# A bucket sort of 206,250 edges: two-slot rows in place of four-slot rows, with word rows, paired columns and contiguous rank sums

### Which function is being tuned?

```python
def _gat_conv(x, W, a_src, a_dst, b, src, dst):
    h = (x @ W).reshape(n, H, C_OUT)
    e = leaky_relu(e_src[src] + e_dst[dst], SLOPE)
    m = segment_max(e, dst, num_segments=n)
    ex = exp(e - m[dst])
    denom = segment_sum(ex, dst, num_segments=n)
    msg = h[src] * (ex / denom[dst])[:, :, None]
    out = segment_sum(msg, dst, num_segments=n)
...
x = x + 0.5 * gat(h, src, dst) + 0.5 * gat(h, dst, src)    # layer 0, both directions
x = x + complement_sum(h, src, dst)                        # layer 1, segment_sum(h[src], dst)
x = x + gat(h, src, dst)                                   # layer 2, over dst
x = x + edge_attention(h, edge_attr, edge_attr_n2, src)    # layer 3, segments over src
```

### What does the change do?

Rows have QS = 2 slots in place of 4. So a slice issues 32 scatters of 128 rows in place of 16, each row half as long, and NG by its formula goes from 464 to 456. The rows are declared as 32-bit words. The one-hot tiles and the payload are laid out with two columns side by side (62 columns as 31 pairs), so that the matmul of a column reads its operands at a step of 2 elements in place of 62. The product of the rank state and the one-hot goes to a tile of its own with the block index innermost, which the rank sum then reads contiguously. The payload product is one VectorE instruction per plane, and in the sort by `src` one plane (the number of the partition) is made by ScalarE. What the diff leaves out here: the initial fill of the rows with zeros as words, two more index tiles, the number's pieces (3 operations fewer, once), and `unpack` with the shapes of the new rows.

```diff
-QS = 4
+QS = 2
...
-        piece = sb("piece", [P, F, TC], BF16)
-        lanes_h = sb("lanes_h", [P, P, W], BF16)
+        piece = sb("piece", [P, FV, TC], BF16)
+        lanes_w = sb("lanes_w", [P, BK, W], BF16)
+        lanes_2 = sb("lanes_2", [P, P, 2], BF16)
...
+        ranked = sb("ranked", [P, W, BK])
...
-        row_hot = sb("row_hot", [P, P, W], BF16)
-        col_hot = sb("col_hot", [P, 64, W], BF16)
-        load = sb("load", [P, F, 64, W], BF16)
+        row_hot = sb("row_hot", [P, W // 2, P, 2], BF16)
+        col_hot = sb("col_hot", [P, W // 2, 64, 2], BF16)
+        load = sb("load", [P, W // 2, F, 64, 2], BF16)
...
-        send = sb("send", [P, 2, PQ, F, QS], BF16)
+        send = sb("send", [P, 2, PQ, RW // 2], I32)
...
+                        if numbered:
+                            pe.wait_ge(s_lanes, i * 2 + (h + 1))
                         pe.wait_ge(s_send, i * 2 + (h + 1))
                         for c in range(W):
-                            mm = pe.matmul(moved[:, h, 0:64 * F], row_hot[:, :, c], load[:, :, :, c],
+                            mm = pe.matmul(moved[:, h, 0:64 * F], row_hot[:, c // 2, :, c % 2], load[:, c // 2, :, :, c % 2],
...
+                    if numbered:
+                        act.wait_ge(s_col, i * 2 + (h + 1))
+                        nc.scalar.activation(load[:, :, FV, :, :].rearrange("p c q k -> p c (q k)"),
+                                             col_hot[:, :, :, :].rearrange("p c q k -> p c (q k)"), ACT.Copy,
+                                             scale=lane[:, 0:1]).then_inc(s_lanes, 1)
...
-                                send[:, h, t, :, :].rearrange("p f q -> p (f q)"), None).then_inc(s_scat[h], 16)
+                                send[:, h, t, :], None).then_inc(s_scat[h], 16)
...
-                    st.did(nc.vector.tensor_tensor(state_v, state_v, hot[:, :, :], ALU.mult))
+                    st.did(nc.vector.tensor_tensor(ranked[:, :, :].rearrange("p w b -> p b w"), state_v, hot[:, :, :], ALU.mult))
                     st.did(nc.vector.tensor_reduce(lift[:, :], above[:, :, :], AX.X, ALU.add))
                     st.wait()
-                    st.did(nc.vector.tensor_reduce(pos_f[:, :], state_v.rearrange("p b w -> p w b"), AX.X, ALU.add))
+                    st.did(nc.vector.tensor_reduce(pos_f[:, :], ranked[:, :, :], AX.X, ALU.add))
...
-                    st.did(nc.vector.tensor_tensor(col_hot[:, :, :], lanes_h[:, 0:64, :],
-                                                   pq[:, 1:2, :].to_broadcast([P, 64, W]), ALU.is_equal))
-                    st.did(nc.vector.tensor_tensor(row_hot[:, :, :], lanes_h[:, :, :],
-                                                   pq[:, 0:1, :].to_broadcast([P, P, W]), ALU.is_equal))
-                    st.wait()
-                    nc.vector.tensor_tensor(load[:, :, :, :], col_hot[:, :, :].unsqueeze(1).to_broadcast([P, F, 64, W]),
-                                            piece[:, :, bass.ds(i * (2 * W) + h * W, W)].unsqueeze(2).to_broadcast([P, F, 64, W]),
-                                            ALU.mult).then_inc(s_payload, 1)
+                    wide = [P, W // 2, P, 2]
+                    nc.vector.tensor_tensor(col_hot[:, :, :, :], lanes_2[:, 0:64, :].unsqueeze(1).to_broadcast([P, W // 2, 64, 2]),
+                                            pq[:, 1, :].rearrange("p (c k) -> p c k", k=2).unsqueeze(2).to_broadcast([P, W // 2, 64, 2]),
+                                            ALU.is_equal).then_inc(s_col, 1)
+                    st.did(nc.vector.tensor_tensor(row_hot[:, :, :, :], lanes_2[:, :, :].unsqueeze(1).to_broadcast(wide),
+                                                   pq[:, 0, :].rearrange("p (c k) -> p c k", k=2).unsqueeze(2).to_broadcast(wide),
+                                                   ALU.is_equal))
+                    dve.wait_ge(s_col, i * 2 + (h + 1))
+                    for f in range(FV):
+                        v = piece[:, f, bass.ds(i * (2 * W) + h * W, W)].rearrange("p (c k) -> p c k", k=2)
+                        mm = nc.vector.tensor_tensor(load[:, :, f, :, :], col_hot[:, :, :, :],
+                                                     v.unsqueeze(2).to_broadcast([P, W // 2, 64, 2]), ALU.mult)
+                        if f == FV - 1:
+                            mm.then_inc(s_payload, 1)
+                        else:
+                            st.did(mm)
...
-        target_quads = nc.dram_tensor("target_quads", (SLOTQ + NS * DUMP, 3 * QS), BF16).ap()
-        source_quads = nc.dram_tensor("source_quads", (SLOTQ + NS * DUMP, 5 * QS), BF16).ap()
+        target_quads = nc.dram_tensor("target_quads", (SLOTQ + NS * DUMP, 3 * QS // 2), I32).ap()
+        source_quads = nc.dram_tensor("source_quads", (SLOTQ + NS * DUMP, 5 * QS // 2), I32).ap()
```

More of the change, by code:

```diff
@@ L163, in bucket_edges @@
     RW = QS * F
+    FV = F - 1 if numbered else F
     with Phase(nc) as ctx:
@@ L168, in bucket_edges @@
         key_block = sb("key_block", [P, TC], BF16)
-        piece = sb("piece", [P, F, TC], BF16)
-        lanes_h = sb("lanes_h", [P, P, W], BF16)
+        piece = sb("piece", [P, FV, TC], BF16)
+        lanes_w = sb("lanes_w", [P, BK, W], BF16)
+        lanes_2 = sb("lanes_2", [P, P, 2], BF16)
+        lane_i, lane = sb("lane_i", [P, 1], I32), sb("lane", [P, 1])
         hot = sb("hot", [P, BK, W], BF16)
@@ L203, in bucket_edges @@
                                                       sem("places_ready"), sem("places_copied"))
+        s_col, s_lanes = sem("columns_ready"), sem("partitions_ready")
         s_past, s_init = sem("pool_past_wait"), sem("slots_emptied")
@@ L219, in _ @@
             def _(sp):
-                sp.dma_start(quads[0:SLOTQ, :].rearrange("(p g) f -> p (g f)", p=P).rearrange("p (r c) -> p r c", c=NG),
-                             const["zeros_h"][:, 0:NG].unsqueeze(1).to_broadcast([P, RW, NG])).then_inc(s_init, 16)
+                sp.dma_start(quads[0:SLOTQ, :].rearrange("(p g) f -> p (g f)", p=P).rearrange("p (r c) -> p r c", c=NG).bitcast(F32),
+                             const["zeros"][:, 0:NG].unsqueeze(1).to_broadcast([P, 2 * F, NG])).then_inc(s_init, 16)
                 sp.wait_ge(s_pad, 1)
@@ L231, in _ @@
                 nc.gpsimd.iota(dump_i[:, :], [[DUMP, NS]], base=SLOTQ, channel_multiplier=0).then_inc(s_numbered, 1)
-                nc.gpsimd.iota(number, [[1, TC]], base=0, channel_multiplier=TC).then_inc(s_numbered, 1)
+                nc.gpsimd.iota(number, [[1, TC]], base=0, channel_multiplier=0).then_inc(s_numbered, 1)
+                nc.gpsimd.iota(lane_i[:, :], [[0, 1]], base=0, channel_multiplier=1).then_inc(s_numbered, 1)
                 pool.wait_ge(s_init, 16)
@@ L275, in take @@
                     act.wait_ge(s_moved, i * 2 + (h + 2))
-                    nc.scalar.copy(send[:, h, :, :, :], moved[:, h, 0:64 * F].rearrange("p (f t q) -> p t f q", f=F, q=QS)
+                    nc.scalar.copy(send[:, h, :, :].bitcast(BF16).rearrange("p t (f q) -> p t f q", q=QS), moved[:, h, 0:64 * F].rearrange("p (f t q) -> p t f q", f=F, q=QS)
                                    ).then_inc(s_send, 1)
@@ L290, in _ @@
                 dve.sem_inc(s_pad, 1)
-                st.did(nc.vector.tensor_copy(lanes_h[:, :, :], const["lanes"][:, :].unsqueeze(2).to_broadcast([P, P, W])))
-                dve.wait_ge(s_numbered, 3)
+                st.did(nc.vector.tensor_copy(lanes_w[:, :, :], const["lanes"][:, 0:BK].unsqueeze(2).to_broadcast([P, BK, W])))
+                st.did(nc.vector.tensor_copy(lanes_2[:, :, :], const["lanes"][:, :].unsqueeze(2).to_broadcast([P, P, 2])))
+                dve.wait_ge(s_numbered, 4)
+                st.did(nc.vector.tensor_copy(lane[:, :], lane_i[:, :]))
                 st.did(nc.vector.tensor_copy(units[:, :], units_i[:, :]))
@@ L322, in _ @@
                     whole_number(bits, number, None, 3)
-                    whole_number(bits, bits, 255, None)
                     as_piece(3, bits)
-                    whole_number(bits, number, None, 11)
-                    as_piece(4, bits)
                 else:
@@ L334, in block_hot @@
                     return nc.vector.tensor_tensor(
-                        hot[:, :, :], lanes_h[:, 0:BK, :],
+                        hot[:, :, :], lanes_w[:, :, :],
                         key_block[:, bass.ds(i * (2 * W) + h * W, W)].unsqueeze(1).to_broadcast([P, BK, W]), ALU.is_equal)
@@ L441, in place @@
                     dve.wait_ge(s_moved, i * 2 + (h + 1))
-                    st.did(nc.vector.tensor_tensor(col_hot[:, :, :], lanes_h[:, 0:64, :],
-                                                   pq[:, 1:2, :].to_broadcast([P, 64, W]), ALU.is_equal))
-                    st.did(nc.vector.tensor_tensor(row_hot[:, :, :], lanes_h[:, :, :],
-                                                   pq[:, 0:1, :].to_broadcast([P, P, W]), ALU.is_equal))
+                    wide = [P, W // 2, P, 2]
[14 more added lines that the diff above has]
```

(21 more changed lines are left out.)

### Where does the old version spend its time?

The page is one execution under the profiler, slowest core; times in us unless marked ns, Lnnn a source line. Parts: engine busy times, 40 slices in busy tenths (PEclk is TensorE's granted clock), DMA queues, the critical chain, the costliest instruction groups (busy, mean ns, idle before and its releaser), DMA issues. The chain is left out here.

```text
span 20880.8 us, 370481 instructions
## 1 busy us (share of the span) xinstructions
PE 14329.2 (69%) x97628; PEld 12792.7 (61%) x97628; DVE 14338.4 (69%) x43708; ACT 6736.2 (32%) x18802; POOL 12713.6 (61%) x11987
## 2 busy tenths in 40 slices
PE   2534665777766777744443488887788888888887
PEld 1211115777766777743333387786688888888887
DVE  8867765888867888841111288888577777777775
ACT  0000003555545555520000166665233333333332
POOL 3854763666646666647777277775465555555553
PEclk9999999999978888965555599998788898898987
DMA  0000003221243211251112422224211111111114
GB/s 6 1 19 1 2 3 59 49 49 49 48 37 53 48 48 48 48 46 51 51 51 51 29 52 51 51 51 40 39 41 41 41 41 41 41 41 41 41 41 33
DMA packets 500387, 820.53 MB, mean 39 GB/s; under 512 B 281806, under 2 KB 319012, under 8 KB 499236
## 3 DMA queue, kind: packets, MB, share of 16 engines
q0 software_dynamic: 382976, 756.79, 17.7%
q1 hardware_dynamic: 116772, 58.22, 2.0%
HBM read 782.78 MB, written 31.46 MB: 39 GB/s over the span
## 5 line engine op out<-in xcount | busy, mean ns | idle before, releaser
L1661 DVE CUSTOM_DVE_ANT_0 e_junk<-e_spread_ps,e_far 128x512 bf16<-128x512 f32 x3712 | 2521.2, 689 | 1143.3 <-PE e_spread_ps L1583 1008.6
L1459 POOL DMA_INDIRECT e_krow<-in_edge_attr,e_idx x1856 | 1802.0, 971 | 2077.9 <-PE e_row_ps L1548 1315.7
L1583 PE MATMUL e_spread_ps<-ident,e_score 128*128 128x128 f32 x14848 | 2497.1, 302 | 38.7 <-DVE e_gmax L1661 37.9
L590 POOL DMA_INDIRECT e0f_rows<-table,e0f_idx x1856 | 1835.5, 989 | 1128.5 <-issue 556.8
L590 POOL DMA_INDIRECT e0b_rows<-table,e0b_idx x1856 | 1815.3, 978 | 1150.9 <-issue 534.7
L590 POOL DMA_INDIRECT e_rows<-table,e_idx x1856 | 1851.6, 998 | 1038.1 <-issue 534.7
L1136 POOL DMA_INDIRECT e_rows<-h_rows,e_idx x1856 | 1806.3, 973 | 753.8 <-issue 485.9
L1459 POOL DMA_INDIRECT e_vrow<-in_edge_attr_n,e_idx x1856 | 1752.5, 944 | 565.6 <-issue 497.4
L1583 PEld LDWEIGHTS e_spread_ps<-ident,e_score 128*128 128x128 f32 x14848 | 2011.4, 158 | 68.8 <-DVE e_gmax L1661 68.0
L1161 PE MATMUL e_sum_ps<-e_rows,e_hot 128*128 128x128 f32 x3712 | 958.1, 440 | 1506.5 <-DMA e_rows<-h_rows,e_idx 1502.3
L1161 PEld LDWEIGHTS e_sum_ps<-e_rows,e_hot 128*128 128x128 f32 x3712 | 826.5, 328 | 1638.0 <-issue 1519.8
(11 more groups left out here) (482 smaller groups left out, 37482.8 us busy)
## 6 DMA issues: line engine op xcount, KB each, us to landing
e0f_rows<-table,e0f_idx POOLq DMA_INDIRECT x1856
e0b_rows<-table,e0b_idx POOLq DMA_INDIRECT x1856
e_rows<-h_rows,e_idx POOLq DMA_INDIRECT x1856
e_rows<-table,e_idx POOLq DMA_INDIRECT x1856
e_krow<-in_edge_attr,e_idx POOLq DMA_INDIRECT x1856
e_vrow<-in_edge_attr_n,e_idx POOLq DMA_INDIRECT x1856
target_quads<-t_send,t_to POOLq DMA_INDIRECT x416
source_quads<-s_send,s_to POOLq DMA_INDIRECT x416
```

The source lines that it names most:

```text
L590: nc.gpsimd.indirect_dma_start(rows[:, r, j, :], None, table[:, :], bass.IndirectOffsetOnAxis(ap=idx[:, r, j:j + 1], axis=0)).then_inc(s_r ...
L1459: nc.gpsimd.indirect_dma_start(ring[:, r % 2, j, :], None, t[:, :], bass.IndirectOffsetOnAxis(ap=idx[:, r, j:j + 1], axis=0)).then_inc(s[r ...
L1583: mm = pe.transpose(spread_ps[:, h % 2, j * P:(j + 1) * P], score[:, r % 2, j, h:h + 1].to_broadcast([P, P]), const["ident"][:, :])
L1661: nc.vector.tensor_tensor_reduce(junk[:, h % 2, :], spread_ps[:, h % 2, :], far[:, r % 2, :], 1.0, -2 * FAR, ALU.add, ALU.max, gmax[:, h:h ...
```

### How fast was the old version?

| what | us |
| --- | --- |
| median of 3 executions (20878.99 to 20893.52) | 20884.67 |
| the profiled execution | 20882.57 |
| span of its profile | 20880.8 |
| from one s_load to the next in the sort by `src` (starts at 2097.44 and 2150.51) | 53.07 |
| GpSimd busy in the stretch 700 to 1100 (sort by `dst`) | 349.85 |
| VectorE busy in the same stretch | 341.79 |
| TensorE busy in the same stretch | 217.74 |
| GpSimd, VectorE, TensorE busy in the stretch 1800 to 2300 (sort by `src`) | 358.51, 355.03, 345.12 |
| start of the tail of the last layer, behind the last edge loop | 20743.85 |

### What happened to the run time?

The edit cost 2.5% of the run time.

The changed kernel takes 21411.36 us (median of 3, 21410.2 to 21415.1) against 20884.67 us: a ratio of 1.0252, interval [1.0229, 1.0275]. It is 527 us slower, 2.5%.

A forecast was written before the change was run, and what follows sets the result against it. The prediction took GpSimd's scatters, partly held behind VectorE's two-input work, to bound the sorts: 700 us lost there, 285 us given back by the loops, net 415 us slower. It forecast 21,300 us, range 21,050 to 21,560.

The forecast's parts named there:

- Twice as many scatters: In both sorts, GpSimd issuing 32 scatters makes a slice 60 us, against 40 us by dst and 53 us by src.
- Scatters stuck behind VectorE's two-input work: In a sort slice, 32 us behind VectorE's two-input instructions, about ten scatters passing, and 22 free ones, 28 us.
- The sum for the sorts: Both sorts, 26 slices each: 520 us added by dst and 182 us by src, together 700 us.
- What the loops give back: In the five edge loops, NG falling 1.7% from some 16,500 us gives back 285 us.
- The way to the other side: Sorts: 32 scatters take 41 us a slice, src wins 312 us, dst loses 26; kernel near 20,310 us; faster 0.13.
- the 2964 us given for one gat loop's gathers: In one gat loop of the kernel before, gathers hold 1835.5 + 1128.5 = 2964 us.

The follow-up runs named there:

- run 2642: Not a follow-up run but a time: the third gat loop took 2642.3 us in the kernel before the change.

### Why was the prediction right in direction and wrong in two terms?

**Twice as many scatters (right, and the main cause).** The prediction held that GpSimd sets a slice, with 16 scatters in it before and 32 after, and that the kernel would lose more in the sorts than the loops give back. With four-slot rows put back alone, the two sorts fell from 3,742 to 2,737 us, by 1,005 us. The whole kernel then took 20,750 us, 0.6% less than the kernel before. The 1,005 us are the cost of the doubled scatters and the main cause of the loss. The other parts of the change, which came with it, win 370 us of that back against the kernel before (1374.3 + 1732.5 = 3106.8 us for both sorts), nearly all of it in the sort by src, where TensorE's matmuls per slice went from 35.8 to 10.8 us. Which of these parts wins how much was not tried one by one. 1,005 - 370 is the 635 us that the sorts lost.

**Scatters stuck behind VectorE's two-input work (right).** The prediction split a slice into 32 us behind VectorE, about ten scatters passing in it, and 22 free ones of 1.26 us. The trace has 31.2 us, ten, and 22 x 1.26 = 27.8 us. That the kind of instruction matters was tested: one more scan (6.62 us, two inputs) in VectorE's idle time made a slice 5.5 us longer, and one more reduce (5.93 us, one input) 0.3 us. That two inputs in SBUF are what counts, and not the size of the output, rests on the gathers of the edge loops: 1.19 us in the median beside a product of two SBUF tiles, 0.95 us at most beside an instruction with one SBUF input that writes 512 elements. One part of the 32 us was not seen ahead: the rank product across blocks went from 3.39 to 5.95 us and holds up scatters, while the rank sum that it shortens, from 6.12 to 3.38 us, let them pass before too. For VectorE the two cancel; for GpSimd the move is a loss by these rows, though no run took it back alone.

**The sum for the sorts (a little too large).** Predicted 520 + 182 = 702 us, measured 481.8 + 153.1 = 635 us. A steady slice takes 59.1 us by dst and 60.0 us by src where 60 was forecast, which accounts for some 23 us. The rest, about 44 us, lies at the ends of the sorts, for which the prediction had no term. By dst the first scatter started at 337 us in place of 352. By src the last two slices of scatters, with no work of VectorE beside them, need 40.4 us each, where a slice of the kernel before took 53.0 us to the end; the first two slices of scatters by src, at 77.4 and 64.2 us, lose part of that again.

**What the loops give back (the term that failed).** The prediction took 1.7% of some 16,500 us, 285 us; the loops gave 106 us. The share itself is no overestimate: the changed kernel and the one with four-slot rows, whose loops lie at the same places in VectorE's list of instructions, differ by 323 us. What was missed is that the change moves the later code. The third gat loop had run 2642 us in the kernel before, when its two sisters took some 2,800, because its first instruction waited 1.2 us per pass and theirs 4.2; in the changed kernel it waited 4.2 us too. With 235 one-column memsets ahead of the loop, which put it 256 instructions behind its old place in the list, that wait fell to 1.2 us, the loop from 2762 to 2602 us (the expected 2642 x 456 / 464 is 2597) and the kernel to 21,218 us. The five loops then gave back 312 us. The traces show what the wait goes with: the DMA queue that the profile calls instruction carried 281 packets in this loop of the changed kernel, 11 in the kernel before and 12 with the loop moved. So of the 527 us lost, 160 us are this loop's place. Moving it also moved the attention loop, which took 33 us less; no extra instruction packets go with that (8 in either kernel), and its cause stays open.

**The way to the other side (did not come about).** It had the scatters cost 41 us a slice once VectorE leaves longer stretches free. VectorE did leave 22 us free, and the scatters still needed 59.2 us, since the stuck ones take 31.2 us of it.

The two misses had opposite signs: the sorts 67 us better, the loops 179 us worse than predicted. That the measured time lies only 111 us above the predicted 21,300 us owes something to luck. The range does not: with either miss alone the kernel would have taken some 21,230 or 21,480 us, both inside 21,050 to 21,560. One row was read too high as well, without weight in the sum: the 2964 us given for one gat loop's gathers hold GpSimd's idle time ahead of the loop, which took 2790 us.

### What carries over to other kernels?

Smaller rows save padding, but an indirect DMA has a price of its own, 1.26 us here for rows of 12, 20, 24 or 40 bytes alike, and more where it meets a VectorE instruction with two inputs in SBUF: count the instructions that a finer row adds on the engine that issues them before counting the slots that it saves. When VectorE and GpSimd run side by side, work that is equal for VectorE is not equal for GpSimd: a cost moved from a reduce into a product of two SBUF tiles can be a loss. And a change at the head of a program moves the loops behind it: compare the time per pass of untouched loops, the "issue" wait at their heads and the instruction packets in their stretch, before a gain or a loss there is put down to the change.

### What did the runs show of the hardware that was not expected?

- The place of a loop in VectorE's list of instructions was worth 3 us per pass: a typical "issue" wait at its head of 4.2 us with the loop's start at instruction 2432 of the list, 1.19 us at 2411 and at 2667, and 4.3 us with the start at 2436 and 2440 (the runs with one more instruction per slice). With 4.2 or 4.3 us the loop's stretch held 281 to 287 packets of the instruction queue, with 1.19 us 11 or 12. The Trainium skill, "Runtime: NRT & Kernel Launch", section "Instruction fetch mechanics", says that instructions are fetched in blocks of 256 and that a taken branch to outside the two blocks held makes the engine wait for a fetch. The packets in the waits agree with that. Which places are good was not mapped, and the trace does not say for which engine a packet is.
- A product of 3,100 f32 elements that writes at a step of 50 elements took 5.95 us against 3.39 us in place, and a reduce that reads at a step of 62 elements 6.12 us against 3.38 us: the step costs about the same on either side.
- TensorE's granted clock was 1.00 in the two sorts before, 2.4 GHz, where the engine was busy 934 of 1,732 us in the one by src. After, busy 284 of 1,886 us, it was 0.57 there, between the levels of 1.2 and 2.4 GHz. The sort did not pay for it, as the matmuls of a slice take 10.8 us of 60.0.
